# Reordered steps and setup of a fused token, attention and feed-forward layer on one core

## The diff under test

The four engines' lists are put in another order, in the setup and in each step.

- The semaphore of the three projections becomes one for each, and V is projected first, its first quarter between parts of the feed-forward products; the last half of Q moves to the start of the next step.
- ScalarE takes K's exponentials between the two halves of `z3_in` and Q's between the two `z3_out` of the next step.
- In a step, GpSimd takes the deviation of tile s+2 first; VectorE takes K's running sum and `key_value` before `norm1` and `query_map`; TensorE takes `head_sums` after the transposes of tile s+2.
- In the setup, W2 is loaded by ScalarE's queue after w_qkv has landed; the tables cover 32 pairs more for tiles 4 and 5 before the late ones (80 pairs in place of 96); `norm2_apply(0, 0)` moves ahead of W2's transposes; the loads of b1, gamma, beta and b2 are spread out.

The diff without the three semaphores' declarations and waits, the body of `project`, and the moved column of ones (`LATE` is now `PAIRS - 6 * TP`):

```diff
-            sp.dma_start(w2_raw.rearrange("p (d f) -> p d f", d=DC),
-                         w2.rearrange("(d p) f -> p d f", p=P)).then_inc(w2_in, 16)
...
+            def numerator(t):
+
+                pool.wait_ge(qs_ready, t + 1)
+                pool.wait_ge(scanned, 2 * t + 2)
+                nc.gpsimd.tensor_tensor(by_seg(eqk[:, 0, :]), by_seg(eqk[:, 0, :]), scan_out[0], MULT).then_inc(num_ready, 1)
+
+            def deviation1(t):
+                rstd_of(t, mean1[:, 1:2], mv1, ve1, ve1_ready, rstd1, rstd1_ready)
+                shift_of(t, mean1[:, 0:1], rstd1, rstd1_ready, shift1, shift1_ready)
+
+            def deviation2(t):
+                rstd_of(t, mean2[:, 1:2], mv2, ve2, ve2_ready, rstd2, rstd2_ready)
+                shift_of(t, mean2[:, 0:1], rstd2, rstd2_ready, shift2, shift2_ready)
+
             def step(s, half, rows):
                 more = rows and (not is_static(s) or s < ROW_TILES - POOL_LEAD)
-                first = is_static(s) and s == -1
+                if has(s, 2):
+                    deviation1(s + 2)
+                if is_static(s) and s == 0:
+                    coefs(4, 0, 0)
+                    coefs(4, 0, 1)
                 if has(s, 0):
 
                     pool.wait_ge(xc_ready, s + 1)
                     if is_static(s):
                         pool.wait_ge(b2_in, 16)
                     nc.gpsimd.tensor_tensor(h1[:, half, :], h1[:, half, :], b2_bc, ADD).then_inc(h1b_ready, 1)
-                if more and not first:
+                if more:
+                    if is_static(s) and s == 1:
+                        pool.wait_ge(tables_ready, 2)
                     powers(s + POOL_LEAD, 1 - half, 0)
-                if has(s, 2) and (not is_static(s) or s > -2):
-                    rstd_of(s + 2, mean1[:, 1:2], mv1, ve1, ve1_ready, rstd1, rstd1_ready)
-                    shift_of(s + 2, mean1[:, 0:1], rstd1, rstd1_ready, shift1, shift1_ready)
-                if has(s, 1):
-
-                    pool.wait_ge(qs_ready, s + 2)
-                    pool.wait_ge(scanned, 2 * (s + 1) + 2)
-                    nc.gpsimd.tensor_tensor(by_seg(eqk[:, 0, :]), by_seg(eqk[:, 0, :]), scan_out[0], MULT).then_inc(num_ready, 1)
-                if more and not first:
+                if has(s, 1):
+                    numerator(s + 1)
+                if more:
                     powers(s + POOL_LEAD, 1 - half, 1)
                 if has(s, 0):
                     rstd(s, ve3, ve3_ready, rstd3, rstd3_ready)
                 if has(s, 1):
-                    rstd_of(s + 1, mean2[:, 1:2], mv2, ve2, ve2_ready, rstd2, rstd2_ready)
-                    shift_of(s + 1, mean2[:, 0:1], rstd2, rstd2_ready, shift2, shift2_ready)
-                if first:
-                    pool.wait_ge(tables_ready, 1)
-                    for r in range(2):
-                        powers(s + POOL_LEAD, 1 - half, r)
+                    deviation2(s + 1)
                 if more:
                     coefs(s + POOL_LEAD, 1 - half, 0)
                     coefs(s + POOL_LEAD, 1 - half, 1)
 
 
             pool.wait_ge(first_operands, 1)
-            for r in range(2):
-                powers(1, 1, r)
+            powers(1, 1, 0)
+            powers(1, 1, 1)
+            deviation1(0)
             pool.wait_ge(coef_ready, 1)
             coefs(1, 1, 0)
-            rstd_of(0, mean1[:, 1:2], mv1, ve1, ve1_ready, rstd1, rstd1_ready)
-            shift_of(0, mean1[:, 0:1], rstd1, rstd1_ready, shift1, shift1_ready)
             coefs(1, 1, 1)
             pool.wait_ge(second_tables, 1)
-            for r in range(2):
-                powers(2, 0, r)
+            powers(2, 0, 0)
+            powers(2, 0, 1)
             pool.wait_ge(w_abs_done, 8)
-            for r in range(2):
-                coefs(2, 0, r)
-            step(-2, 0, True)
-            step(-1, 1, True)
+            coefs(2, 0, 0)
+            deviation1(1)
+            numerator(0)
+            coefs(2, 0, 1)
+            powers(3, 1, 0)
+            deviation2(0)
+            powers(3, 1, 1)
+            coefs(3, 1, 0)
+            coefs(3, 1, 1)
+            pool.wait_ge(tables_ready, 1)
+            powers(4, 0, 0)
+            powers(4, 0, 1)
             all_steps(pool, step)
...
+            def z3_in(t, g):
+                if g == 0:
+                    act.wait_ge(sc3_ready, t + 1)
+                part = y_ff[:, 1024 * g:1024 * g + 1024]
+                nc.scalar.activation(part, part, ACT.Identity, bias=half_up, scale=sc3
+                                     ).then_inc(z3_ready, 1)
...
 
                 if has(s, -1):
                     z3_out(s - 1, 0)
+                if has(s, 1):
+                    exps(s + 1, (1,))
+                if has(s, -1):
+                    z3_out(s - 1, 1)
+                if has(s, 2):
+                    norm1_apply(s + 2, half)
                 if has(s, 0):
                     z1_out(s)
-                if has(s, -1):
-                    z3_out(s - 1, 1)
                 if rows:
                     rows_out(s + K_LEAD)
-                if has(s, 0):
-                    gelu(s, 0)
-                if has(s, 2):
-                    norm1_apply(s + 2, half)
-                if has(s, 1) and has(s, 2):
-                    carry(s + 1)
-                if has(s, 1):
-                    den_out(s + 1)
                 if has(s, 2):
                     xT_out(s + 2)
                 if has(s, 0):
+                    gelu(s, 0)
+                if has(s, 1) and has(s, 2):
+                    carry(s + 1)
+                if has(s, 0):
                     gelu(s, 1)
+                if has(s, 1):
+                    den_out(s + 1)
+                if has(s, 0):
                     square3_of(s)
+                    z3_in(s, 0)
                 if has(s, 2):
                     exps(s + 2, (0,))
+                if has(s, 0):
+                    z3_in(s, 1)
                 if has(s, 1):
                     norm2_apply(s + 1, 1 - half)
-                if has(s, 0):
-                    z3_in(s)
-                if has(s, 2):
-                    exps(s + 2, (1,))
+
+            def spread_vector(dst, src, n, arrived):
+                act.dma_start(dst, src.rearrange("(a n) -> a n", a=1).to_broadcast([P, n])).then_inc(arrived, 16)
 
             act.wait_ge(planes_T, 2)
             nc.scalar.activation(g_T, ps_v[:, 0:2 * P].rearrange("p (a n) -> p a n", a=2), ACT.Copy
                                  ).then_inc(g_T_ready, 1)
             for j in range(4):
                 w_sum(0, j)
+            act.wait_ge(wqkv_in, 16)
+            act.dma_start(w2_raw.rearrange("p (d f) -> p d f", d=DC),
+                          w2.rearrange("(d p) f -> p d f", p=P)).then_inc(w2_in, 16)
             for j in range(3):
                 w_rescale(0, j)
             rows_out(0)
             w_rescale(0, 3)
+            norm1_apply(0, 0)
+            w_evacuate(0, 0)
+            xT_out(0)
+            w_evacuate(0, 1)
             w_sum(1, 0)
-            w_evacuate(0, 0)
-            w_evacuate(0, 1)
             w_sum(1, 1)
+            exps(0, (0,))
             w_evacuate(0, 2)
             w_evacuate(0, 3)
-            norm1_apply(0, 0)
-            xT_out(0)
             w_sum(1, 2)
+            exps(0, (1,))
             w_sum(1, 3)
-            w_evacuate(0, 4)
-            w_evacuate(0, 5)
-            exps(0, (0,))
-            w_evacuate(0, 6)
-            w_evacuate(0, 7)
-            exps(0, (1,))
             rows_out(1)
-            w_rescale(1, 0)
-            nc.scalar.activation(late_squares, squares[:, :, :, 4 * TP:PAIRS], ACT.Copy).then_inc(squares_out, 1)
+            for n in range(4, 8):
+                w_evacuate(0, n)
             nc.scalar.activation(ident_half, ident[:, :], ACT.Copy).then_inc(ident_ready, 1)
-
             carry(0)
             den_out(0)
             norm1_apply(1, 1)
             xT_out(1)
-            for j in range(1, 4):
+            nc.scalar.activation(late_squares, squares[:, :, :, 6 * TP:PAIRS], ACT.Copy).then_inc(squares_out, 1)
+            for j in range(3):
                 w_rescale(1, j)
+            norm2_apply(0, 0)
+            w_rescale(1, 3)
+            act.wait_ge(tables_ready, 1)
+            w_evacuate(1, 0)
+            w_evacuate(1, 1)
+            spread_vector(b1_bc, b1, FF, bc_in)
+            exps(1, (0,))
+            w_evacuate(1, 2)
+            w_evacuate(1, 3)
+            spread_vector(gamma_bc, gamma, FF, bc_in)
             rows_out(2)
-            for n in range(4):
-                w_evacuate(1, n)
-            exps(1, (0,))
-            for n in range(4, 8):
-                w_evacuate(1, n)
-            exps(1, (1,))
-            act.wait_ge(wT_out, 16)
-            for dst, src, n, arrived in ((b1_bc, b1, FF, bc_in), (gamma_bc, gamma, FF, bc_in), (beta_bc, beta, FF, bc_in),
-                                         (b2_bc, b2, D, b2_in)):
```

(159 more changed lines are left out.)

## What the kernel has to compute

```python
h = tok(x)                                  # 256 rows of 512, from a state-space kernel: Re(sum of C * dA**l)
h = concatenate([h, txt], axis=1)           # (8, 333, 512)
# attention: qkv = layernorm(h) @ w_qkv; q, k = elu(.) + 1; per-head decay
running_kv   = decay_scan(k * v, decay)     # s_t = decay * s_{t-1} + x_t
running_ksum = decay_scan(k, decay)
den = clip(sum(q * running_ksum, -1), 1e-6)
h = h + (q * running_kv / den) @ w_out
# feed-forward: rows quantized to 8 bits, weights to -1, 0, 1
a = gelu(bitlinear(layernorm(h), w1, b1))   # 512 -> 2048
h = h + bitlinear(layernorm(a) * gamma + beta, w2, b2)   # 2048 -> 512
```

## Where the time went without the edit

| what | before |
|---|---|
| profiled execution | 748.35 us, span 746.6 us |
| busy: PE, DVE, ACT, POOL | 593.7, 539.1, 410.6, 339.8 us |
| PE busy in 100 to 130, 130 to 160, 160 to 190 us | 26.71, 5.86, 23.81 us of 30 |
| PE busy in 220 to 280, 400 to 460, 460 to 520 us | 56.01, 56.31, 58.55 us of 60 |
| granted TensorE clock in the same three | 0.94, 0.97, 0.98 |
| chain of waits, share of the span | PE 35%, DVE 24%, issue 13%, ACT 5%, POOL 1% |

### Profiler output for the unedited kernel

How to read it: one execution, slowest core, us unless ns; L and a number is a source line. 1 busy time by engine, 2 the same in 40 slices (tenths; PEclk the granted TensorE clock), 3 DMA queues, 4 the chain that set the end, 5 groups by cost and what they waited for, 6 DMA issues and landing times.

```text
span 746.6 us, 12898 instructions
## 1 busy us (share of the span) xinstructions
PE 593.7 (80%) x4800; PEld 442.3 (59%) x4800; DVE 539.1 (72%) x791; ACT 410.6 (55%) x521; POOL 339.8 (46%) x381
## 2 busy tenths in 40 slices
PE   2148278049999899898999999999999999999553
PEld 2038257028568577585685775877786777677221
DVE  5995332928888797786887967877877887787742
ACT  1576247025566655665556556657666665766342
POOL 0088920395685765855857758521211221121100
PEclk9558679659999999999999999999999999999876
DMA  6950103200101111011011110011010001000000
GB/s 231 411 201 2 29 15 151 62 0 16 39 20 29 29 29 28 15 27 36 20 28 28 28 28 17 28 44 30 15 29 21 11 27 28 14 14 16 15 14 11
DMA packets 29538, 34.28 MB, mean 46 GB/s; under 512 B 18004, under 2 KB 19412, under 8 KB 28604
## 3 DMA queue, kind: packets, MB, share of 16 engines
q1 hardware_dynamic: 28924, 30.37, 13.5%
q10 hardware_dynamic: 576, 3.41, 1.2%
HBM read 24.07 MB, written 10.96 MB: 47 GB/s over the span
## 4 chain that ended last, share of the span: by engine, by line
PE 35%; DVE 24%; issue 13%; ACT 5%; POOL 1%; DVEq 0%; ACTq 0%; POOLq 0%
PE bank L1179 9%; PE bank_pair L1152 7%; PE bank L1138 7%; DVE arena L922 6%; PE bank_qk L1124 6%; DVE small L926 6%; PE bank_qk L1162 2%; DVE attn_work L860 2%; DVE small L882 2%; ACT arena L579 1%; DVE attn_work L854 1%; PE bank L1021 1%; ACT xT L531 1%; ACT arena L565 1%; DVE attn_work L846 1%
## 5 line engine op out<-in xcount | busy, mean ns | idle before, releaser
L1124 PEld LDWEIGHTS bank_qk<-xT,wqkv_sb 128*128 128x128 f32 x1344 | 157.2, 194 | 19.5 <-issue 10.2
L1124 PE MATMUL bank_qk<-xT,wqkv_sb 128*128 128x128 f32 x1344 | 161.5, 279 | 5.4 <-ACT xT L531 5.3
L904 DVE SCALAR_TENSOR_TENSOR arena<-bank_pair,small,arena 128x1024 f32<-128x1024 f32 x42 | 53.8, 1281 | 68.0 <-PE bank_pair L1152 68.0
L1138 PE MATMUL bank<-w2T,arena 128*128 128x512 bf16 x336 | 88.6, 400 | 7.0 <-ACT arena L565 7.0
L426 POOL TENSOR_TENSOR small<-small 128x1 f32<-128x1 f32 x63 | 35.0, 555 | 125.8 <-DVE small L917 122.5
L1152 PE MATMUL bank_pair<-w1T,arena 128*128 128x512 bf16 x336 | 90.0, 416 | 1.5 <-ACT arena L572 0.8
L597 ACT ACTIVATE arena<-arena 128x1024 f32<-128x1024 f32 x42 | 44.2, 1053 | 74.6 <-DVE arena L904 74.6
L1179 PE MATMUL bank<-wout_sb,arena 128*128 128x512 f32 x168 | 78.1, 609 | 2.2 <-DVE arena L874 2.2
L1124 PE MATMUL bank<-xT,wqkv_sb 128*128 128x128 f32 x672 | 78.6, 275 | 0.0
L1124 PEld LDWEIGHTS bank<-xT,wqkv_sb 128*128 128x128 f32 x672 | 76.7, 192 | 0.1
L387 POOL TENSOR_TENSOR kprod<-tab 128x512 f32 (+1 forms) x30 | 43.4, 1445 | 70.8 <-DVE tab L766 35.4
(11 more groups left out here) (159 smaller groups left out, 1109.0 us busy)
## 6 DMA issues: line engine op xcount, KB each, us to landing
arena<-in_L_ffn_w_dram SPq DMA_DIRECT2D x2, 4096.0 KB, 22.0
h_sb<-token_rows SPq DMA_DIRECT2D x21, 256.0 KB
out_dram<-arena SPq DMA_DIRECT2D x20, 256.0 KB
token_rows<-kst SPq DMA_DIRECT2D x16, 256.0 KB, 2.6
wqkv_sb<-in_L_attn_w_qkv_dram SPq DMA_DIRECT2D x1, 3072.0 KB, 24.7
token_rows<-in_txt_dram SPq DMA_DIRECT2D x1, 1232.0 KB
w1T<-in_x_dram SPq DMA_DIRECT2D x1, 1024.0 KB, 5.5
wout_sb<-in_L_attn_w_out_dram SPq DMA_DIRECT2D x1, 1024.0 KB, 19.1
```

The costliest lines, as they stand in the source:

```text
L904: V.scalar_tensor_tensor(g_ff[:, part], pair[:, :], r1, b1_bc[:, part], MULT, ADD).then_inc(gpre_ready, 1)
L1124: ins = nc.tensor.matmul(bank[:, f * P:(f + 1) * P], wqkv_sb[:, k, w0 + f * P:w0 + (f + 1) * P], xT[:, k, :], start=(k == 0), stop=(k == D ...
L1138: ins = nc.tensor.matmul(ps_o[:, :], yqT[:, f, :], w2T[:, f, :], start=(f == 0), stop=(f == FC - 1))
```

## Timing with the edit

New time over old: 1.130, so slower.

The changed kernel took 846.2 us (median of 4 runs, 844.41 to 847.06) against 748.79 us before: ratio 1.130, 95% interval 1.1275 to 1.1321, 97 us slower. The profiled span is 842.6 us.

A forecast was written before the change was run, and what follows sets the result against it. The prediction took TensorE to bound the steps, and a chain through VectorE, GpSimd and ScalarE the setup and step 0. It summed 749 - 31 (setup and step 0) - 13 (later steps) = 705 us, range 684 to 728.

The forecast's parts named there:

- In the steps TensorE bounds the kernel: In the steps, not in the setup or step 0: TensorE is busy 56 to 58.5 us of every 60.
- has projections and rows to fill such gaps: In the steps: TensorE's other work would fill gaps left by the exponentials, so a slower kernel was held unlikely.
- The gain counted in the steps: Later steps: head_sums behind tile s+2's transposes saves 13 us, for its 13.9 us wait and the lower clock together.
- The way named as the strongest to the other side: ScalarE, all 21 steps: y waits 1.2 us each for K's and Q's exponentials, 50 us, giving 768 us; slower 0.04.
- 31 us counted: Setup and step 0: 31 us saved of the 47.18 us that three waits of TensorE add up to.
- tile 1's deviation ahead of tile 3's row operands: Setup, GpSimd: tile 1's transposes, after 17.67 us of TensorE idling, come earlier; 10 us saved.
- VectorE's late tables were to run earlier: Step 0: tile 0's second normalization applied early, tables beside W2's transposes; head_sums' 19.32 us wait shrinks by 13 us.
- Tile 2's deviation was to come first on GpSimd: Ahead of tile 2's transposes: TensorE's 10.19 us wait behind GpSimd's row operands shrinks by 8 us.

## Afterwards

### Why the prediction was wrong

**The result in one sentence.** The new setup saves 20 us, as a run of it with the old steps showed (729.3 us), but the new order of the steps costs 117 us, because the engines' in-order lists now put work whose input comes late ahead of another tile's work that is ready, and this closes a loop of waits through VectorE, ScalarE, GpSimd and TensorE that sets the length of the step.

**What the loop shows as.** A step takes 34.1 us in the changed kernel with and without token rows; before it took 29.7 us with and 25.6 us without. A length that doesn't fall when work falls away points to a chain of waits, and the trace has that chain: from one scale of y at 433.94 us to the next at 468.13, over all four engines. TensorE, busy 276.01 of 300 us before (160 to 460 us), is busy 242.81, though VectorE's and ScalarE's total work is the same within 3 us.

**The main cause, by parts.**
- Tile s+2's normalization, transposes and V ahead of tile s's first product. z1 of tile s (the rounded input of that product) was transposed at 443.16 us and evacuated only at 449.19, since ScalarE first waited for tile s+2's shift, which needs VectorE and GpSimd; TensorE idled 5.97 us. This part, with GpSimd's new list, added to the old steps took 827.2 in place of 729.3 us (98 us). Taking it out of the changed kernel, with GpSimd's list kept, gave 54 us back.
- K's exponentials between y's halves. Alone on the old steps they took 779.2 us (50 us). With the old steps they ran ahead of y's scale (in one step from 395.94 us, with y scaled at 399.25); now they come behind it, and key_map, the second half of y and its evacuation come behind them.
- The residual and second normalization behind y's scale: 22 us more on top of that (801.4 us).
- The sizes don't add up, since the parts lengthen one loop: 98 and 72 us when added to the old steps, 117 us in the changed kernel. All three taken out of it together gave 747.3 us, so they are 99 of the 117 us; 18 us stay with the other moves, and which of them costs it is open.

**The step that failed: "In the steps TensorE bounds the kernel."** The busy share (56 to 58.5 of 60 us) was read as a property of the stage, so the new order was given no cost in the steps. It was a property of the old order: another order left TensorE idle a fifth of the time, and the steps lost 117 us. From it followed the second wrong step, that TensorE "has projections and rows to fill such gaps". Its list is in order too, and the work that could fill the gap stands behind the work that waits. The Trainium skill, PSUM — Partial Sum Buffer, section "Engine vs sequencer instructions", says that the queues of ScalarE, VectorE and GpSimd are strict FIFO and that matmuls start in program order; the trace agrees, with z1 ready for 6.0 us behind a normalization that it has nothing to do with.

**The gain counted in the steps: 13 us, none came.** The prediction counted on one wait of TensorE in the steps, for the head sums of the attention (13.9 us), and on the clock that falls behind it. The wait did go, as forecast: the changed kernel's list of TensorE's waits in the steps doesn't have it. But tile s+2's normalization, put ahead of z1's evacuation so that the transposes come ahead of the head sums, brought 95.0 us of waits (200 to 760 us), and the granted clock fell from 0.95 and 0.99 to 0.91 in the two stretches where it was to rise.

**The way named as the strongest to the other side** was K's and Q's exponentials on the path of every step: 2.4 us a step, 50 us, 768 us, inside a chance of 4% for slower. K's alone cost 50 us, so the chance was far too low; that the sum agrees is luck. It was to come from K's and Q's together, evenly over 21 steps; it came from K's alone, some 5 us in each step without rows and 0.9 us in each with rows. What Q's cost was not measured alone. The way left out the table load (1.28 us between the halves, at 435.40) and the larger part, tile s+2's work ahead of tile s's, which the diff showed and the prediction counted only as a gain in step 0. On the table load, the Trainium skill, ScalarE: Activation LUTs, section "What ACT_TABLE_LOAD costs", gives about 1.28 us for it and 1.38 us for a drain beside it. The trace agrees on the first (1.28 us); it shows no drain beside it here, the load begins 0.02 us after the first half's end and the exponentials 0.02 us after the load.

**The setup: right in direction, 31 us counted, 20 measured.** Three waits of TensorE were to shrink.
- GpSimd was to take tile 1's deviation ahead of tile 3's row operands (10 us). That held at its place: tile 1's transposes came at 86.84 in place of 96.80 us. Of those 10 us about 5 were left at step 0, whose z1 was evacuated at 122.86 us (with the old steps) in place of 127.91.
- VectorE's late tables were to run earlier, so that step 0's head sums come sooner (13 us). This failed: the tables were smaller and began at 112.25 us in place of 127.62, but ended at 136.80 in place of 141.68, and the head sums still waited 18.63 us in place of 19.32. What the prediction left out is that GpSimd now works beside them. Before, GpSimd stood idle while they ran (33.07 us of waiting for them). With the new setup and the old steps it made row operands, and the tables took 24.6 us in place of 14.1: their last six instructions, of 960 columns, took 12.0 us, where six of 1152 had taken 8.1 us. In the changed kernel GpSimd waits at the end of the tables, and the last of the six took 1.16 us in place of 1.90; TensorE and ScalarE were idle at that point in both.
- Tile 2's deviation was to come first on GpSimd (8 us). That held: the idling ahead of tile 2's transposes, 10.19 us before, was gone. With these transposes at 149.23 in place of 165.36, 16 of the 20 us were saved by then.

### What to carry to other kernels

In a software pipeline of in-order engines, a diff of orders is read by asking of every moved instruction when its last input comes, and what that is ready now stands behind it on the same engine; where two engines' answers refer to each other's tiles, the sum of that loop, not any engine's busy share, is the length of the step. A step that stays equally long when part of its work ends (34.1 us with and without rows here) is a sign of such a loop. Undoing one part of it gives back less than the part costs alone (54 us against 98, nothing against 50 here); adding each part to a good order tells more.

### What was not expected of the hardware

The price of a place in a list was not a property of the instruction. K's exponentials, 1.2 us on ScalarE with a table load of 1.28 us, cost 50 us when they were put between y's halves in the old steps; taken from there to behind the second normalization in the changed steps they gave back nothing (848.5 against 846.2 us), and beside the move of z1's evacuation 21 us (795.9 against 817.1 us).

VectorE was slower where GpSimd worked beside it. The same instruction on 128x960 f32 values took 1.16 us at 129.32 us in the changed kernel and 1.90 us at 134.90 us with the new setup and the old steps. Around it (us; busy time of PE, weight loads, DVE, ACT, POOL; clock, DMA share, GB/s), first the changed kernel:

```profile
124.00:130.40 6.40, 0.00 (x0) 0.00 (x0) 6.30 (x7) 0.00 (x0) 0.00 (x0) 0.59 0.00 0
...
126.00:137.00 11.00, 0.00 (x0) 0.00 (x0) 10.90 (x7) 0.00 (x0) 10.54 (x6) 0.58 0.02 5
```

GpSimd's own instructions on 128x512 values took 1.80 and 1.98 us there, and 1.06 us at 137.57 us in the changed kernel.
